# Four-stage image network on one core: the call order of TensorE, VectorE and ScalarE rearranged

### Which function is being tuned?

```python
def _L0_conv_ref(x, w1, w2):        # drop a box round the maximum of the top-k channels
    M = sigmoid(relu(x.mean((2, 3)) @ w1.T) @ w2.T)
    ...
    return where(in_top_k, x * outside_box * lam, x)

def _L1_conv_ref(x, w_in, w_out):   # L2 is alike, with one peak and other masks
    fs = fftshift(fft2(einsum('mc,bchw->bmhw', w_in, x)))
    energy = segment_sum(abs(fs).mean(1) * high_mask, angle_bin)   # 90 bins, smoothed
    gain = ...                      # by the bins of the highest peaks
    return x + einsum('cm,bmhw->bchw', w_out, ifft2(fs * gain).real)

def _L3_conv_ref(x, ...):
    x = x + conv_bn_depthwise_3x3(x)
    x = x + ffn(x)                  # 1x1 convs 128 -> 256 -> 128 with ReLU
    x = x + windowed_attn(x)        # 7x7 windows, 4 heads, focused linear attention
    x = x + conv_bn_depthwise_3x3(x)
    x = x + ffn(x)
    return x
```

### Which lines change?

No instruction is added or taken away; the calls inside `step_` of TensorE, VectorE and ScalarE stand in another order. On TensorE the attention projections 3 and 4 come ahead of `project(j, 1)`, projection 7 and the first energies come ahead of the second ffn, and a fifth expansion is issued in the step of its image before. On VectorE two boxes and a drop move behind the window convolution, the additions `attn_add` 3 to 7 come earlier among the taps and peaks, the maximum of the next image comes before the first power, and the position addition of the next image moves to the end of the step. ScalarE's first queries move to the end of the step in the same way. The attention part is interleaved anew on all three engines. The diff is cut to its core: VectorE's start, middle and end of the step, ScalarE's end, and the second half of TensorE's.

```diff
@@ -823,6 +813,8 @@
                     relu_b(i, 7)
                 if mid:
                     key_squares(i + 1, 0)
+                    take_queries(i + 1, 0)
+                    query_squares(i + 1, 0)
 
             step_(-3, False, False, False, True)
             step_(-2, False, False, True, True)
...
@@ -1269,202 +1261,202 @@
 
             def step_(i, att, mid, front, pre):
                 j = i + 2
-                if att:
-                    add_position(i, 0)
-                    relu_keys(i, 0)
                 if mid:
                     expand_add(i + 1, 0)
                     expand_add(i + 1, 1)
                     expand_add(i + 1, 2)
                     expand_add(i + 1, 3)
+                    expand_add(i + 1, 4)
                 if att:
                     query_cubes(i, 0)
                     add_position(i, 1)
                     relu_keys(i, 1)
-                if mid:
-                    expand_add(i + 1, 4)
-                    expand_add(i + 1, 5)
-                if att:
                     key_reciprocals(i, 0)
                     key_variance(i, 0)
                 if mid:
                     tap_f(i + 1, 0)
-                    tap_f(i + 1, 1)
                 if att:
                     query_cubes(i, 1)
                     query_reciprocals(i, 0)
+                if mid:
+                    tap_f(i + 1, 1)
+                if att:
                     query_variance(i, 0)
                 if mid:
+                    expand_add(i + 1, 5)
+                    expand_add(i + 1, 6)
                     tap_f(i + 1, 2)
+                if att:
+                    add_position(i, 2)
+                if mid:
                     tap_f(i + 1, 3)
-                    expand_add(i + 1, 6)
-                    expand_add(i + 1, 7)
+                if att:
+                    key_reciprocals(i, 1)
+                if mid:
                     tap_f(i + 1, 4)
                 if att:
-                    add_position(i, 2)
+                    key_variance(i, 1)
                 if mid:
                     tap_f(i + 1, 5)
                 if att:
                     relu_keys(i, 2)
-                    key_reciprocals(i, 1)
                 if mid:
...
                     key_reciprocals(i, 7)
                     key_variance(i, 7)
+                if mid:
+                    ffn_add_f(i + 1, 5)
+                if att:
+                    query_reciprocals(i, 7)
+                    denominators(i, 6)
+                    query_variance(i, 7)
+                    normalizers(i, 6)
+                    take_y(i, 6)
                 if front:
                     box(j, 0)
-                if att:
-                    denominators(i, 6)
-                    normalizers(i, 6)
-                    query_variance(i, 7)
-                    take_y(i, 6)
-                if front:
                     box(j, 1)
                     drop(j, 0)
-                    drop(j, 1)
-                if mid:
-                    ffn_add_f(i + 1, 6)
                 if att:
                     denominators(i, 7)
                     normalizers(i, 7)
                     take_y(i, 7)
-                if front:
-                    box(j, 2)
+                if mid:
+                    ffn_add_f(i + 1, 6)
                 if att:
                     window_conv_add(i, 0)
                     window_conv_add(i, 1)
                 if front:
-                    box(j, 3)
+                    drop(j, 1)
                 if att:
                     window_conv_add(i, 2)
                     window_conv_add(i, 3)
@@ -1473,74 +1465,85 @@
                     window_conv_add(i, 6)
                     window_conv_add(i, 7)
                 if front:
+                    box(j, 2)
+                    box(j, 3)
                     drop(j, 2)
                 if att:
                     attn_add(i, 0)
+                if front:
+                    drop(j, 3)
+                if att:
                     attn_add(i, 1)
                     attn_add(i, 2)
-                if front:
-                    drop(j, 3)
                 if mid:
                     ffn_add_f(i + 1, 7)
                 if att:
                     tap_b(i, 0)
                     tap_b(i, 1)
                     tap_b(i, 2)
+                    attn_add(i, 3)
                     tap_b(i, 3)
+                    attn_add(i, 4)
                     tap_b(i, 4)
                     tap_b(i, 5)
                     tap_b(i, 6)
-                    attn_add(i, 3)
-                    attn_add(i, 4)
                     tap_b(i, 7)
                     tap_b(i, 8)
+                if pre:
+                    maximum(i + 3)
+                if front:
+                    power(j, 0)
+                if att:
                     tap_b(i, 9)
-                if front:
-                    power(j, 0)
-                if att:
-                    attn_add(i, 5)
                 if front:
                     weigh(j, 0)
                 if att:
                     tap_b(i, 10)
                     tap_b(i, 11)
                     tap_b(i, 12)
-                if pre:
-                    maximum(i + 3)
-                if att:
                     tap_b(i, 13)
                 if front:
-                    for s in range(0, 2):
+                    peaks(j, 0, 0)
+                if att:
...
                 if front:
                     for s in range(11, 17):
                         peaks(j, 0, s)
                 if att:
-                    tap_b(i, 16)
                     tap_b(i, 17)
                 if front:
                     scale_spectra(j, 0)
+                if att:
...
@@ -1592,6 +1607,9 @@
                     ffn_add_b(i, 5)
                     ffn_add_b(i, 6)
                     ffn_add_b(i, 7)
+                if mid:
+                    add_position(i + 1, 0)
...
@@ -1982,8 +1997,8 @@
                 if att:
                     turn(i, 0)
                     turn(i, 1)
+                    attn_proj(i, 0)
                     turn(i, 2)
-                    attn_proj(i, 0)
                     attn_proj(i, 1)
                     attn_proj(i, 2)
                     turn(i, 3)
@@ -1991,52 +2006,46 @@
                 if front:
                     project(j, 0)
                 if att:
-                    turn(i, 5)
+                    attn_proj(i, 3)
+                    attn_proj(i, 4)
                 if front:
                     project(j, 1)
                     project(j, 2)
                 if att:
-                    attn_proj(i, 3)
+                    turn(i, 5)
                 if front:
                     rows_dft(j, 0)
-                if att:
-                    attn_proj(i, 4)
-                    turn(i, 6)
-                if front:
                     columns_dft(j, 0)
                     rows_dft(j, 1)
+                    rows_dft(j, 2)
+                    columns_dft(j, 1)
                 if att:
                     attn_proj(i, 5)
+                    turn(i, 6)
+                if front:
+                    fold(j, 0)
+                if att:
                     turn(i, 7)
+                if front:
+                    energies(j, 0)
+                if att:
                     attn_proj(i, 6)
-                if front:
-                    columns_dft(j, 1)
-                    rows_dft(j, 2)
-                if att:
+                    attn_proj(i, 7)
                     ffn_b_in(i, 0)
-                if front:
-                    fold(j, 0)
-                if att:
-                    attn_proj(i, 7)
-                if front:
-                    energies(j, 0)
-                    columns_dft(j, 2)
-                if att:
                     ffn_b_out(i, 0)
                     ffn_b_in(i, 1)
+                    ffn_b_in(i, 2)
+                if front:
+                    columns_dft(j, 2)
+                if att:
+                    ffn_b_out(i, 1)
                 if front:
                     inverse(j, 0)
-                if att:
-                    ffn_b_in(i, 2)
-                if front:
                     inverse_rows(j, 0)
                     fold(j, 1)
-                if att:
-                    ffn_b_out(i, 1)
+                    energies(j, 1)
+                if att:
                     ffn_b_out(i, 2)
-                if front:
-                    energies(j, 1)
-                if att:
                     ffn_b_in(i, 3)
                     ffn_b_out(i, 3)
                     ffn_b_in(i, 4)
@@ -2055,12 +2064,13 @@
                     project_keys(i + 1, 0)
                 if front:
                     expand(j, 0)
-                if mid:
-                    project_queries(i + 1, 0)
-                if front:
                     expand(j, 1)
                     expand(j, 2)
+                if mid:
+                    project_queries(i + 1, 0)
+                if front:
                     expand(j, 3)
```

(98 more changed lines are left out.)

341 lines of the change are left out of this document (140 added, 201 removed).

### What did one profiled run look like?

The page is one execution under the profiler, slowest core; times in us unless marked ns, Lnnn a source line. Parts: engine busy times, 40 slices in busy tenths (PEclk is TensorE's granted clock), DMA queues, the critical chain, the costliest instruction groups (busy, mean ns, idle before and its releaser), DMA issues.

```text
span 5254.0 us, 129587 instructions
## 1 busy us (share of the span) xinstructions
PE 4609.8 (88%) x50448; PEld 3306.6 (63%) x50448; DVE 4574.2 (87%) x9092; ACT 3203.3 (61%) x9735; POOL 635.3 (12%) x656
## 2 busy tenths in 40 slices
PE   4699898899888899889899889899889999888987
PEld 4466666666666666666666666666666666666655
DVE  4698998898999898999898998898999898999875
ACT  1266665566665566665566665566665566665565
POOL 1011111011111011111011110011111011111011
PEclk7799999999999999999999999999999999999998
DMA  1000001000000000000000000100000000000000
GB/s 57 19 20 26 20 32 32 32 20 26 20 32 32 32 21 26 20 32 32 32 20 26 20 32 32 32 16 30 20 32 32 32 16 30 20 32 32 20 14 14
DMA packets 83850, 140.19 MB, mean 27 GB/s; under 512 B 65953, under 2 KB 66579, under 8 KB 78995
## 3 DMA queue, kind: packets, MB, share of 16 engines
q1 hardware_dynamic: 73004, 80.52, 5.0%
q0 software_dynamic: 10240, 51.39, 2.5%
HBM read 67.64 MB, written 64.23 MB: 25 GB/s over the span
## 4 chain that ended last, share of the span: by engine, by line
PE 48%; DVE 36%; issue 8%; ACT 6%; DMA 1%; POOL 0%; SPq 0%; DVEq 0%; ACTq 0%; POOLq 0%
DVE yz L1257 10%; DVE work L1160 6%; PE FB L1736 5%; PE FB L1744 5%; PE QY L1866 4%; PE FB L1653 4%; PE BM L1785 3%; PE KV L1826 2%; PE KV L1773 2%; PE QY L1826 2%; PE QY L1843 2%; PE FB L1696 2%; PE KV L1756 2%; PE QY L1812 2%; DVE m L987 2%
## 5 line engine op out<-in xcount | busy, mean ns | idle before, releaser
L1257 DVE SCALAR_TENSOR_TENSOR yz<-x5p,wts,yz 128x784 f32<-128x784 f32 x1024 | 1055.5, 1031 | 39.9 <-ACT yz L629 22.1
L1160 DVE SCALAR_TENSOR_TENSOR work<-x2p,wts,work 128x784 f32<-128x784 f32 x1024 | 1076.3, 1054 | 14.3 <-ACT work L539 0.2
L1866 PE MATMUL QY<-hid_b,wts 128*128 128x392 f32 x1024 | 427.4, 554 | 173.6 <-DVE x5p L1244 160.1
L437 POOL TENSOR_TENSOR k<-k 128x512 f32<-128x512 f32 x256 | 360.9, 1410 | 1741.4 <-ACT k L574 1331.7
L1866 PEld LDWEIGHTS QY<-hid_b,wts 128*128 128x128 f32 x1024 | 191.2, 205 | 361.6 <-DVE x5p L1244 172.9
L443 POOL DMA_DIRECT2D out_dram<-yz x128 | 70.8, 553 | 2873.0 <-DVE yz L1268 2864.6
L1744 PE MATMUL FB<-hid_f,wts 128*128 128x392 f32 x1024 | 391.0, 504 | 30.2 <-ACT hid_f L547 25.5
L1736 PE MATMUL FB<-work,wts 128*128 128x392 f32 x1024 | 398.9, 512 | 16.3 <-DVE work L1160 8.9
L547 ACT ACTIVATE hid_f<-FB,b,wts 128x392 f32<-128x392 f32 x512 | 321.4, 675 | 126.3 <-PE FB L1736 102.8
L574 ACT ACTIVATE k<-k 128x128 f32<-128x128 f32 x1024 | 302.7, 304 | 137.6 <-DVE k L1187 135.4
L1785 PEld LDWEIGHTS BM<-onecol,q 128*64 128x64 f32 x8192 | 263.8, 139 | 130.3 <-ACT q L603 68.4
(11 more groups left out here) (239 smaller groups left out, 10209.1 us busy)
## 6 DMA issues: line engine op xcount, KB each, us to landing
img<-in_x_dram SPq DMA_DIRECT2D x32, 1568.0 KB, 6.8
out_dram<-yz POOLq DMA_DIRECT2D x128, 392.0 KB, 2.6
maps_dram<-xe_sb SPq DMA_DIRECT2D x128, 98.0 KB
scr<-maps_dram SPq DMA_DIRECT2D x256, 49.0 KB, 2.1
tabs<-in_tabs_dram SPq DMA_DIRECT2D x1, 1891.0 KB
wts<-in_wts_dram SPq DMA_DIRECT2D x1, 817.5 KB
img<-in_sel_dram SPq DMA_DIRECT2D x1, 306.2 KB
rows<-in_rows_dram SPq DMA_DIRECT2D x3, 64.0 KB
```

Source lines behind the costliest of these rows:

```text
L437: nc.gpsimd.tensor_tensor(k3[:, r % 2, :, :], k2[:, :, :], k1[:, :, :], ALU.mult).then_inc(k3_ready, 1)
L1160: ins = V.scalar_tensor_tensor(d, x2v[:, c * CROW + dy:(c + 1) * CROW + dy, dx:dx + W], wat["dw0"][:, taps[k]:taps[k] + 1], d, ALU.mult, A ...
L1257: ins = V.scalar_tensor_tensor(d, x5v[:, c * CROW + dy:(c + 1) * CROW + dy, dx:dx + W], wat["dw1"][:, taps[k]:taps[k] + 1], d, ALU.mult, A ...
L1866: ins = M((BY, BQ)[r % 2][:, 0:BPIX], wat["f1w2"][:, j * C:(j + 1) * C], hid_b[:, r % 2, j, :], start=(j == 0), stop=(j == 1))
```

### How fast was the old version?

| | us |
|---|---|
| median of 3 runs | 5246.08 (5245.23 to 5249.13) |
| profiled execution | 5256.14 |
| its span | 5254.0 |
| ScalarE busy | 3203.3 (61%) |
| GpSimd busy | 635.3 (12%) |
| TensorE weight loads | 3306.6 (63%) |

### What was expected?

TensorE (88% busy) and VectorE (87%) were taken to bound the kernel together. 1.5 + 3.9 - 1.5 - 1.0 = 2.9 us an image, 87 us over some 30 steps, gave 5160 us, between 5080 and 5262.

### What happened to the run time?

Faster: a run takes 3.0% less time than it did.

The kernel after takes 5092.98 us (median of 4 runs, 5084.27 to 5108.89) beside 5247.6 us for the kernel before in the same comparison: a ratio of 0.9703, 95% interval 0.9672 to 0.9734, so 3.0% faster. The profiled execution has a span of 5106.8 us (5254.0 before), 147.2 us less; its mean granted TensorE clock is 0.968 (0.941 before).

A forecast was written before the change was run, and what follows sets the result against it.

The forecast's parts named there:

- The gain at the attention projections: VectorE's waits for attention projections 1, 3 and 4 before the second convolution: some 1.5 us and some 3.9 us an image back.
- a new wait at the first energies: Spectral chain starts later on TensorE, so VectorE waits anew at the first energies: 1.5 us an image taken off.
- 1.0 us at the end of the step: First expansion still waits for its maps from DRAM, with one tap fewer behind the second gain: about 1 us lost.
- the maximum search fills the time before the first power: On VectorE, the maximum search was to fill the time before the power while the spectral chain starts later; no separate size.
- the waits for the last second-ffn results: At the step's end, VectorE's 3.36 us wait for the last second-ffn result was to stay.
- the earlier place of the last attention addition: TensorE's 4.96 us wait for this addition was to shrink; counted as nothing, since VectorE works through that stretch.
- The attention half was forecast at zero: Attention part, where both engines have almost no idle time: counted zero, with the largest uncertainty.
- The route to the slower side: Five expansions wait for VectorE's additions, delaying next keys and queries; early attention stalls: 4 us a step, about 5280 us; slower 0.18.
- only a shorter idle time can move the end: Whole kernel: nothing is removed, so only VectorE's idle time, about 21 us an image, could shrink.
- the 87 us forecast: Whole kernel: net gain of 2.9 us an image over some 30 full steps, giving 5160 us.

### Why was the prediction right in its direction and range, and wrong in its sum?

The kernel was forecast at 5160 us, within 5080 and 5262, and took 5093: the direction and the range held, and the gain was 5.2 us in each of some 30 full steps instead of 2.9. The main cause of the measured 154 us is the new order in the second half of the step, from the attention output to the second ffn. With that half alone the kernel took 5147.7 us, 2.0% less than before; with the attention half alone, 5233.8 us, 0.5% less. In the profiled executions, 147.2 us apart, the gain has two parts: VectorE's waits for other engines fell by 87.4 us, and another 65.2 us came from VectorE starting its instructions earlier behind each other; the durations grew by 5.5 us.

**The gain at the attention projections was sized too high.** The prediction read 1.97, 1.23 and 2.72 us of waits in one step and counted 5.4 us an image. The mechanism was right: the wait before the attention additions fell from 127.6 to 9.5 us. But that is 3.7 us an image. The step that was read was one with a slow TensorE clock; the same stretch of the next step, from the first tap of the second convolution to the first power, has a clock of 1.00 and is 5 us shorter. The windows view of the kernel before (length, busy us of PE, PEld, DVE, ACT and POOL with instructions, granted clock, DMA share, GB/s):

```profile
2547.85:2565.19 17.34, 15.52 (x246) 12.32 (x243) 11.39 (x13) 6.09 (x12) 0.00 (x0) 0.80 0.26 94
2709.67:2721.97 12.30, 12.30 (x247) 10.25 (x244) 11.21 (x14) 6.16 (x12) 0.00 (x0) 1.00 0.36 132
```

In the second of them, instead of the two waits of 1.23 and 2.72 us, there is none and one of 0.29 us:

```profile
2717.03 0.56 DVE L1244 TENSOR_TENSOR x5p<-QY,x5p 128x392 f32<-128x392 f32 x1
2717.88 0.57 DVE L1244 TENSOR_TENSOR x5p<-QY,x5p 128x392 f32<-128x392 f32 x1 [0.29 <-PE QY L1843]
```

Of the 30 steps that have this stretch, eight have some slow clock in it, and there all waits before the attention additions come to 5.9 to 7.6 us a step; in the other 22 they are 2.8 to 4.1 us. The total, 127.6 us for 32 images, would have given 4.0 us.

**The losses that were taken off did not come where they were expected.** Two were counted: 1.5 us an image for a new wait at the first energies, and 1.0 us at the end of the step, where the first expansions are added. With only the moves that the prediction named (two boxes and the drops behind the window convolution, projections and additions 3 and 4 earlier, the maximum search ahead of the first power) the kernel took 5223.9 us, 0.55% faster: VectorE's wait for energies rose from 41.4 to 102.9 us, so that the counted loss was real there, and larger than counted, at 1.9 us an image. In the full change it is 43.3 us, as the energies also stand earlier on TensorE. Before the expansions the wait fell, from 53.0 to 38.5 us. Two steps of the forecast held: the maximum search fills the time before the first power, where the wait fell from 28.3 to 8.5 us, and the waits for the last second-ffn results, one of which was 3.36 us in the step that was read, stayed (138.9 and 143.8 us in all). Other losses came that the sum did not have: the wait for the magnitudes ahead of the first energies rose from 3.1 to 20.2 us, the maximum search waits 14.2 us longer for its image, the logits of the box drop are waited for 18.0 us where they were not before, and the query cubes and key reciprocals wait 27 us more together. The additions alone gained 118 us, and 87.4 us are left of it in the balance of all waits.

**The orders of two engines are one change.** When TensorE and ScalarE got their whole new second half and VectorE only the named moves, the kernel took 5335.5 us, 1.5% slower than before. TensorE waited 3.88 us for the last attention addition, with the third column transform behind it, and VectorE then 4.74 us for that transform's spectrum. The prediction had counted nothing for the earlier place of the last attention addition. By this trace it is what lets TensorE's new order pay; no run moved it alone.

**The attention half was forecast at zero, and is worth 0.5%.** Its waits fell by 7.3 us only in the balance, so that the zero for waits held; what it gains are 21.5 us of starts. The position addition on VectorE and the first queries on ScalarE, which the diff moves to the end of the step, have in effect not moved: in the loop, the end of one step is the start of the next, and across that border both engines have these calls in the order they had. Only TensorE's expansions and first queries changed places there. The route to the slower side, five expansions that hold up the next keys, did not occur.

**What the prediction missed: how VectorE's neighbours depend on each other.** It took VectorE's busy time, 4574.2 us of the span, as fixed, and said that only a shorter idle time can move the end. The busy time, in which overlapping records count once, fell to 4533.4 us. An instruction that needs the result of the one directly before it starts 0.035 us behind its recorded end, an independent one 0.083 us ahead of it. The new order alternates taps, peak stages and small reciprocals, and has 559 such dependent pairs fewer (2904 to 2345): 559 x 0.118 = 66 us, and 65.2 were measured. The product is not always so close: for the new second half alone it gives 34 us where 41.7 were measured, for the new attention half alone 31 where 21.5 were. Two runs changed little else than VectorE's neighbours. With eight taps moved next to each other or out of the peak chains in the kernel after, it took 5179.6 us instead of 5093.0; in the profiled executions, 62.6 us apart, 54.6 us of that are starts, and some 30 us of the distance between the medians stay unexplained. With five of VectorE's instructions moved between dependent ones in the kernel before, it took 5237.1 us instead of 5256.8, a ratio of 0.9965 (0.9951 to 0.9978), with 21.5 us of starts gained and 7.2 us of waits lost in the balance. The Trainium skill, VectorE: DVE Perf Modes, section "The DRAIN you can't avoid", says of eight copies in a row that a semaphore after each costs nothing extra over one after the last. Here, where an instruction waits for its neighbour's own result, the trace differs, by 0.118 us a pair, and the measurement decides.

That the range held the time is thus partly luck: the net of the waits came out at 87.4 us, close to the 87 us forecast, from a gain that was too high and from losses of which the counted ones did not come and uncounted ones did; and the starts, 65.2 us that were not in the sum, are about the distance between the forecast 5160 and the measured 5093.

Left open: how much of the gain the clock gives. The time in the lower level fell from 625 to 325 us in the profiled executions. A good part of that belongs to the change in order: in the kernel before, TensorE waits 4.9 to 5.3 us for the last attention addition in all 32 steps, and in 30 of them the granted clock falls during this wait; in the kernel after the wait is 1.1 us, and the clock falls in none of them. What the lower level costs is not one figure. In the kernel after, the period of a full step is about 150.4 us where no slow clock falls into it and 160.6 us in the one where 20 us do. Its four executions, 5084 to 5109 us, are the slower the lower their mean clock (0.975 to 0.968). Yet with the chains of neighbours regrouped it took 5172 us at 0.974, and the kernel that was 1.5% slower than before has a clock of 0.952, above the 0.941 of the kernel before. So some of the waits that went are waits that a slow clock had made: before the attention additions an estimated 30 of the 127.6 us, as eight steps with slow clock waited there some 4 us longer than the others. But the clock alone does not decide the time. No run changed the clock alone.

### What carries over to other kernels?

Count waits over the whole run before sizing one from a single step, and look at the granted clock of the step that is read. On a VectorE that is nearly full, put an independent instruction between two that depend on each other: here that saved about 0.118 us a pair, for short instructions as for long ones, and such pairs can be counted in the trace. Look at the waits afterwards, since each move shifts them too. Move calls on two engines together: the new order of TensorE and ScalarE behind a VectorE that had only part of its own was worse here than no change.

### What did the runs show of the hardware?

How soon a VectorE instruction starts depends on whether it needs the result of the one directly before it. If it does, it starts 0.035 us behind that one's recorded end; if it does not, 0.083 us ahead of it. The two values are the same behind peak stages of 0.25 us and behind taps of 1.03 us. So the recorded durations overlap, and their sum (5013.1 us in the kernel before) is larger than the time in which VectorE is busy (4574.2 us).

TensorE's granted clock fell during its own waits: in one step of the kernel before it waited 4.96 us for the last attention addition, and the matmuls that followed took 2.98 us where four of them take 1.58 us in the kernel after, which waits 1.13 us there. The windows view of the kernel before has a granted clock of 0.68 in these ten microseconds, the mean of a part at the lower level of 1.2 GHz and a part at 2.4 GHz:

```profile
2580.00:2590.00 10.00, 9.15 (x23) 5.59 (x24) 9.72 (x19) 2.10 (x5) 0.00 (x0) 0.68 0.01 2
```

This agrees with the Trainium skill, TensorE: Matmul & The Clock Gate, section "Why this matters for your kernels", by which a gap between bursts of matmuls brings the lower level back.
